# Mixing stage: each sequence's gathered expert rows are added in its own turn, ahead of its predecessor's path products

## The diff under test

The eight additions of a sequence's two halves move into its own turn, between `rms_norm` and `weigh`; in turn 0, which has neither, they end the turn. The order on GpSimd stays.

```diff
@@ def body(b, r, gate, paths_on, out_on, _):  (VectorE)
                 if out_on:
                     rms_norm(b - 2, r)
+                if 1 <= b < NB:
+                    mix(2 * b)
+                    mix(2 * b + 1)
                 if paths_on:
                     weigh(b - 1)
                 if gate:
@@
                 if out_on:
                     dve.wait_ge(S("g_ready"), b // 2)
                     gated_residual(b - 2)
-                if b % 2 == 1 and b < NB:
-                    for n in range(2 * b - 2, 2 * b + 2):
-                        mix(n)
+                if b == 0:
+                    mix(0)
+                    mix(1)
```

## The computation

```python
xn = _layernorm(x)
# attention: four paths, weighted by a softmax/sigmoid gate, then RMS norm and W_o
o = p_ctx[..., 0:1] * fir_s + p_ctx[..., 1:2] * fir_l + p_ctx[..., 2:3] * delta_out + p_val[..., None] * v
s = _rmsnorm(o, norm_w).reshape(b, l, H * DV) @ W_o
# experts
for e in range(E):
    h = gelu(xf @ w1[e] + b1[e])
    out = out + combine[:, e:e + 1] * (h @ w2[e] + b2[e])
g = silu(out + shared)
x = x + s * g
```

## Baseline

| | |
|---|---|
| median of 3 runs | 1393.48 us (1392.38 to 1398.85) |
| profiled execution | 1394.69 us, span 1392.9 us |
| TensorE busy | 1130.2 us (81%) |
| VectorE busy | 1111.3 us (80%) |
| ScalarE busy | 847.1 us (61%) |
| GpSimd busy | 732.0 us (53%) |
| the chain that ended last | PE 41%, DVE 31%, ACT 10% of the span |
| `mix` additions (L1878) | 64, of 344 ns median, 564.3 to 676.1 us |

### Profiler output for the unedited kernel

One profiled execution on the slowest core, in us unless ns is written; L12 is line 12 of the kernel. 1 busy time (PEld: TensorE's weight loads), 2 busy tenths in 40 slices (PEclk: granted clock), 3 DMA queues, 4 the chain that ended last, 5 costly groups with the idle time before them and its releaser, 6 DMA issues.

```text
span 1392.9 us, 21898 instructions
## 1 busy us (share of the span) xinstructions
PE 1130.2 (81%) x6730; PEld 893.4 (64%) x6730; DVE 1111.3 (80%) x2318; ACT 847.1 (61%) x1252; POOL 732.0 (53%) x472
## 2 busy tenths in 40 slices
PE   3979999687999999888558887888777878888773
PEld 1446767576999996455445654665666666666672
DVE  5277775998799998877654556999899989999995
ACT  2589983343444444655344457877788877778753
POOL 0056885001000003777200009999899989999994
PEclk9979996799999999988679998999899999999976
DMA  8003446657555541111200000000000000000002
GB/s 264 4 25 77 88 92 160 181 151 221 132 135 129 127 96 37 44 45 44 92 1 1 0 0 0 1 1 1 2 0 0 0 1 0 0 0 1 1 1 61
DMA packets 176394, 77.25 MB, mean 55 GB/s; under 512 B 111389, under 2 KB 166566, under 8 KB 175910
## 3 DMA queue, kind: packets, MB, share of 16 engines
q1 hardware_dynamic: 171802, 65.39, 18.4%
q0 software_dynamic: 4496, 10.76, 2.5%
HBM read 49.04 MB, written 27.07 MB: 55 GB/s over the span
## 4 chain that ended last, share of the span: by engine, by line
PE 41%; DVE 31%; ACT 10%; issue 9%; DMA 3%; SPq 2%; POOL 2%; DVEq 1%; ACTq 0%; POOLq 0%
DVE RF L1867 9%; PE bank L552 7%; DVE RW L787 7%; ACT bank L659 4%; PE bank L539 3%; DVE RP L761 3%; PE bank L529 2%; DMA RH<-xs_d 2%; PE bank L1278 2%; PE bank L1105 2%; DVE RP L758 2%; PE bank L1179 2%; PE bank L482 2%; PE bank L1169 2%; PE bank L1079 1%
## 5 line engine op out<-in xcount | busy, mean ns | idle before, releaser
L440 POOL TENSOR_TENSOR RW<-RW 128x1024 f32<-128x1024 f32 x256 | 494.1, 1967 | 175.5 <-ACT RW L641 143.8
L787 DVE SCALAR_TENSOR_TENSOR RW<-RW,RP,bank 128x1024 f32<-128x1024 f32 x256 | 313.5, 1277 | 36.4 <-ACT bank L659 35.7
L659 ACT ACTIVATE bank<-RW 128x1024 f32<-128x1024 f32 x256 | 259.8, 1025 | 53.0 <-DVE RW L787 38.4
L552 PEld LDWEIGHTS bank<-con,RW 128*128 128x128 f32 x2048 | 239.5, 147 | 68.6 <-issue 34.9
L552 PE MATMUL bank<-con,RW 128*128 128x128 f32 x2048 | 264.4, 283 | 20.2 <-DVE RW L787 16.0
L995 POOL DMA_INDIRECT RK<-ys_d,slot x64 | 70.2, 1098 | 234.7 <-DMA ys_d<-RH 210.4
L1867 DVE SCALAR_TENSOR_TENSOR RF<-RV,small,RF 128x512 f32<-128x512 f32 x208 | 156.1, 751 | 6.3
L539 PE MATMUL bank<-RK 128*128 128x128 f32 x512 | 88.0, 342 | 90.0 <-DVE RK L777 90.0
L539 PEld LDWEIGHTS bank<-RK 128*128 128x128 f32 x512 | 80.9, 249 | 114.0 <-issue 83.3
L1476 ACT ACTIVATE RH<-bank,eb 128x256 f32<-128x256 f32 x156 | 63.5, 471 | 38.7 <-PE bank L1169 26.6
L1179 PE MATMUL bank<-RW,RH 128*128 128x128 f32 x624 | 79.1, 281 | 3.2 <-ACT RH L1476 2.5
(11 more groups left out here) (264 smaller groups left out, 2141.2 us busy)
## 6 DMA issues: line engine op xcount, KB each, us to landing
RW<-in_w SPq DMA_DIRECT2D x78, 256.0 KB, 2.9
xs_d<-RS SPq DMA_DIRECT2D x1, 4992.0 KB, 17.2
RH<-xs_d SPq DMA_DIRECT2D x39, 128.0 KB, 3.0
ys_d<-RH SPq DMA_DIRECT2D x39, 128.0 KB, 2.9
klv_d<-RA SPq DMA_DIRECT2D x8, 512.0 KB
RH<-klv_d SPq DMA_DIRECT2D x16, 256.0 KB, 3.5
RA<-in_x SPq DMA_DIRECT2D x4, 512.0 KB, 6.1
klv_d<-RT SPq DMA_DIRECT2D x8, 256.0 KB
```

What stands on the lines that cost most here:

```text
L440: pool.tensor_tensor(Z[:, h].rearrange("p (i j) -> p i j", i=NK), sim[:, q % 2, h, 0, :].unsqueeze(2).to_broadcast([P, NK, NK]), sim[:, q ...
L552: mm = pe.matmul(pb[2 + e // 4][:, (e % 4) * P:(e % 4 + 1) * P], Z[:, h, e * P:(e + 1) * P], ident, start=(h == 0 and e % 4 == 0), stop=(h ...
L659: act.activation(SG[:, h % RING, :], Z[:, h, :], ACT.Sigmoid).then_inc(S("sg_done"), 1)
L787: dve.scalar_tensor_tensor(Z[:, h, :], Z[:, h, :], t8[:, q % 2, h, 7:8], SG[:, h % RING, :], ALU.is_ge, ALU.mult).then_inc(S("mk_done"), 1)
```

## Measured

The kernel now needs 0.84% more time.

The changed kernel took 1401.79 us (median of 9 runs, 1395.67 to 1406.7), the kernel before 1393.36 (9 runs, 1377.96 to 1400.43). The ratio is 1.0084, with a 95% interval from 1.0056 to 1.0112: slower by about 11.7 us (7.8 to 15.6). The forecast was 1411 us, 1402 to 1417: the direction is right, the loss is about two thirds of what was forecast, and the time lies at the bottom edge of the range.

The account below looks back on a forecast made before the run. The chain of waits was to be bound by a loop through GpSimd's gathers: 19.15 us plus about 0.85 gives 20.0 a turn; 22 us late, less 4.2 given back, about 18 lost. Predicted 1411 us, between 1402 and 1417.

Parts of the forecast that it names:

- The loop and its length: GpSimd's sum and gathers, landing, last additions, products and handover close a loop: 19.15 us a turn, over 17.7.
- stretched gathers: Gathers issued while VectorE adds stretch from 0.94 up to 3.72 us; allowed about 0.85 a turn, about 2 at start.
- the first products: Start of mixing: they wait for the sixteenth gather, issued at 560.82, and begin at 566.5 instead of 558.02.
- six turns: First to seventh products: turns of 20.0 us end at 686.5 instead of 664.46, 22 us late.
- the last turn: End of mixing: no additions before its products, so it gives back 4.2 us.
- The other side: Rows land before VectorE reaches its gap, 17 us leave the chain, giving 1376 us; faster had chance 0.06.
- Landing: Part of the loop after the last gather issue, until its rows have landed: 2.5 us.

## Afterwards

### Why the direction was right and the size too large

**Main cause: rows on demand.** The change put VectorE's additions ahead of the path products in the very turn for which GpSimd had only just issued the gathers. GpSimd issues them after its sum of the previous products, so each turn became one loop: sum and issue of eight gathers 13.0 us, landing 2.5, last additions 1.14, products 2.4, handovers 0.1, together 19.15 us, where the turns before took 17.7 on average. The mixing stage grew by 10.6 us (144.0 to 154.6), nearly all of the 11.7 us that the kernel lost. VectorE's waits for rows rose from none to 34.0 us. Two runs show that this is the cause. With the additions in the same place, but of the sequence whose rows had been fetched a turn earlier, the turn was 14.62 us and the kernel took 1376.49 us, 1.25% less than before. With six gathers in place of eight (a quarter of the rows left out, the first expert's row added in their place), the turn fell from 19.1 to 16.75 us and the kernel took 1380.77 us. The same cut in the kernel before the change took 5.0 us off the mixing stage, against 18.2 here.

**The loop and its length: right.** The forecast said 19.15 us from rows of the kernel before, and the trace of the changed kernel has 19.15 in the turn from 577.76 to 596.91 and 19.1 on average; each part came within 0.1 us of its forecast.

**The step that failed: stretched gathers.** On top of the loop the forecast allowed about 0.85 us a turn, and 2 us at the start, for gathers that stretch while VectorE adds, because gathers issued among the additions of the kernel before had taken up to 3.72 us. In the changed kernel no gather took over 1.28 us. The term was 7.1 us in all (six times 0.85, and 2) and came to nothing: 18 forecast less 7 is 11, and the stage grew by 10.6. By parts: the first products 6.6 us later (8.5 forecast), six turns 8.2 longer (13.5 forecast), the last turn 4.2 shorter (4.2 forecast).

In the kernel before, three gathers stretched, to 2.30, 3.72 and 3.71 us. All three were issued in the middle of sixteen additions in a row, and each ended 0.82 to 0.84 us after the last of them. One of the three, first the additions, then the gather:

```profile
598.55 4.27 DVE L1878 SCALAR_TENSOR_TENSOR acc<-RK,scal,acc 128x128 f32<-128x128 f32 x16
```

```profile
599.94 3.72 POOL L995 DMA_INDIRECT RK<-ys_d,slot  x1 [2.77 <-DVE acc L1878]
```

In the changed kernel the additions come in groups of four. From the second turn on, the second group stands behind the last gather, when GpSimd has none to issue, and a gather beside a first group did not stretch:

```profile
591.93 1.17 DVE L1878 SCALAR_TENSOR_TENSOR acc<-RK,scal,acc 128x128 f32<-128x128 f32 x4 [1.72 <-DMA RK<-ys_d,slot]
```

```profile
592.00 0.95 POOL L995 DMA_INDIRECT RK<-ys_d,slot  x1 [0.30 <-issue]
```

In the two kernels with eight additions in a row no gather took over 1.28 us either. But in the kernel before, a gather issued at 566.68, among the first sixteen additions, took only 1.09 us. What decides between stretch and none was not isolated. The Trainium skill's page "SBUF — State Buffer", section "SBUF: two separate sides", says that GpSimd can't write a DMA's descriptors while VectorE runs an operation in a two-port mode, which locks GpSimd out of the port pair that the two share. The three stretched gathers would fit that; that these additions are such operations is not shown by any run here, and the gathers of 0.95 and 1.09 us beside the same additions were not held up.

**The other side: the condition was right.** The forecast named 1376 us for the case that the rows are there when VectorE reaches the gap. With the previous sequence's rows the kernel took 1376.49 us. But that sum, 17 us less, had two errors that cancel: the stage gained 21.2 us, with TensorE's granted clock at 1.00 in all six turns (0.74 to 1.00 before), and 5.1 were lost right behind the stage, where the later end of the additions delayed a load of weights (3.0 were left of that at the end of the span). That the total came out within half a microsecond is luck.

**Landing.** Rows were ready 2.5 us (median) after a gather began, before and after. The Trainium skill's page "DMA: Bandwidth & Descriptors", section "Anatomy of one DMA — SWDGE (gpsimd) path", gives a fit of about 2.0 + bytes / 436e3 in us; for the 64 KB of a gather that is an estimate of 2.15 us. The trace's 2.5 us is 0.35 above it, and decides here.

### What to carry to other kernels

Before work is moved into an idle gap, ask what issues its input, and what that engine waits for: if the issuer waits for something behind the gap, a loop closes, and the sum around it is the new turn. Add up that loop from measured rows and compare it with the present turn. A gap that is too early by one turn is mended by taking the data of the turn before: the same move then lost 0.84% or gained 1.25%. Don't add an allowance for contention from the longest row alone; look at what that row stood beside (here sixteen additions in a row, where the changed kernel has four).

### What the runs showed of the hardware

Identical code ahead of the stage took different times from run to run, and TensorE's granted clock differed with it. In the four profiles in which it was 0.67 to 0.69 between 80 and 100 us, the first gather came at 536.6 to 543.2 us; in the two in which it was 0.91, at 534.3 and 534.7. That scatter, up to 8.9 us, is three quarters of the effect of the change (11.7 us), so a stage is better compared from its own start.

TensorE's granted clock was lower behind some idle stretches. In the kernel before, after 4.97 us without work, the sixteen path transposes took 3.67 us at a granted clock of 0.50 (1.2 GHz, the lower of its two levels), against 1.96 us at 1.00 (2.4 GHz). The length of the idle stretch alone did not decide: after 2.28 us they took 1.97 us at 1.00 in the changed kernel, and after 2.29 us 3.59 us at 0.53 in the kernel whose turns add their own sequence at their end. Nor do these transposes explain why that kernel, with the same additions in two parts and all at turns' ends, was 0.33% faster than the kernel before (0.1 to 0.55%): all eight groups took 20.3 us there and 20.4 before. That gain stays open.
